# Attention blocks of two head groups taken in turn, with both groups' operands on chip

### Which function is being tuned?

```python
def attention_a(x):                      # x: 2048 x 256, after a layer norm; 16 heads of 16
    q, k, v = heads(x @ Wq), heads(x @ Wk), heads(x @ Wv)
    scores = (causal(q @ k.T) + slope[h] * (j - i)) / sqrt(16)
    return softmax(scores) @ v @ Wo + bo

def attention_b(x):                      # keys and values through a latent of 64
    k_lat = (x @ wk_w + wk_b) @ wkl_w + wkl_b
    v_lat = (x @ wv_w + wv_b) @ wvl_w + wvl_b
    q, k, v = heads(x @ wq_w + wq_b), up(k_lat), up(v_lat)
    return softmax(causal(q @ k.T) / sqrt(16)) @ v @ wo_w + wo_b

x = x + attention_a(layernorm(x))
x = x + experts(layernorm(x))            # 64 experts, 8 of them for each token, and a shared one
x = x + attention_b(layernorm(x))
x = x + experts(layernorm(x))
```

### What does the change do?

The blocks are taken in another order: those of groups 0 and 1 in turn, then those of groups 2 and 3 in turn, with blocks of one or two units at both ends. The operands of groups 0 and 1 are both loaded while the projections run (in attention a, blocks (0, 3) and (1, 3) come a little later); those of group 2 are loaded once (0, 3) is scored, those of group 3 once (1, 3) is scored. `Kp[0]` gets memory of its own; `contextT` keeps two blocks instead of four. The staging tiles of the projections lie in other places, in two sets. ScalarE now waits for the staging tiles' stores before its first exponential. VectorE waits, before the first reduce of a block, for the last block with the same b, which is now often the block just before. One load of expert weights is issued after the token rows are out and the routing products are done, not after the shared expert's products.

```diff
-BLOCKS = [(g, b) for g in range(G) for b in (UP if g < G - 1 else DOWN)]
+BLOCKS = [(0, 0), (1, 0), (0, 1), (1, 1), (0, 2), (0, 3), (1, 2), (1, 3),
+          (2, 3), (2, 2), (3, 3), (3, 2), (2, 1), (3, 1), (2, 0), (3, 0)]
+LAST_OF = {g: [b for of, b in BLOCKS if of == g][-1] for g in range(G)}
+LATE_LOADS = ({2: (0, 3), 3: (1, 3)}, {})
+NEXT_LOADS = {6: 2, 8: 3}
...
         elif kind == "turn":
...
-            if item[2] == NB - 2 and 1 <= g < G - 1:
-                loaded[g + 1] = max(turned[item[1:]], scored_group.get(g - 1, dve)) + LOAD
...
-            if p == 1 and j == T - 1:
-                scored_group[g] = pe
+            if p == 1 and g < 2 and (b, j) == (LAST_OF[g], T - 1):
+                loaded[g + 2] = pe + LOAD
...
-        contextT = tile("contextT", [P, 2, KC, S], F32R, core)
-        Kp[0] = contextT[:, 0, :, :]
+        Kp[0] = tile("Kp0", [P, 2, S], F32R, core)
+        contextT = tile("contextT", [P, 2, 2, KC, QB], F32R, core)
...
+            sp.wait_ge(rows_out, 16 * NB * (f + 1))
+            sp.wait_ge(routed, NB * (f + 1))
+            load_weights(EARLY)
             sp.wait_ge(shared_product, NSHARED * (f + 1))
-            load_weights(EARLY)
-            sp.wait_ge(rows_out, 16 * NB * (f + 1))
             load_weights(EARLY + 1)
...
                 load_fresh(0)
+                load_fresh(1)
                 for place in range(NB):
...
-                    load_group(0, slice(b * QB, (b + 1) * QB), first_in[b])
+                    for g in range(2):
+                        if (g, b) not in LATE_LOADS[layer].values():
+                            load_block(g, b)
...
-                for g, b in BLOCKS:
+                for i, (g, b) in enumerate(BLOCKS):
                     n = block_no(layer, g, b)
                     s = g % 2
+                    if i in LATE_LOADS[layer]:
+                        load_block(*LATE_LOADS[layer][i])
                     sp.wait_ge(max_free, layer * MU + mu_of["turn", g, b] + 1)
...
                     sp.wait_ge(neg_in, 64 * (n + 1))
-                    if (g, b) == (0, 1):
-                        for stage in range(NSTAGE[layer]):
-                            sp.wait_ge(part_out[stage], parts_out[layer][stage])
-                        load_fresh(1)
-                        load_group(1, slice(0, S), ops_in[1])
-                    if b == NB - 2 and 1 <= g < G - 1:
-
-                        sp.wait_ge(qk_product, sq_exp(layer, g - 1, NB - 1, T - 1, 1) + 1)
-                        load_group(g + 1, slice(0, S), ops_in[s ^ 1])
+                    if i in NEXT_LOADS:
+                        of = NEXT_LOADS[i]
+                        if of == 2:
+                            for stage in range(NSTAGE[layer]):
+                                sp.wait_ge(part_out[stage], parts_out[layer][stage])
+                        sp.wait_ge(qk_product, sq_exp(layer, of - 2, LAST_OF[of - 2], T - 1, 1) + 1)
+                        load_group(of, slice(0, S), ops_in[of % 2])
...
-                            if bn >= NB:
-                                before = max(n for n in range(bn) if BLOCKS[n % len(BLOCKS)][1] == b)
-                                dve.wait_ge(neg_done, before + 1)
+                            same = [n for n in range(bn) if BLOCKS[n % len(BLOCKS)][1] == b]
+                            if same:
+                                dve.wait_ge(neg_done, same[-1] + 1)
```

More of the change, by code:

```diff
@@ L43 @@
 UP, DOWN = list(range(NB)), list(range(NB))[::-1]
-BLOCKS = [(g, b) for g in range(G) for b in (UP if g < G - 1 else DOWN)]
+BLOCKS = [(0, 0), (1, 0), (0, 1), (1, 1), (0, 2), (0, 3), (1, 2), (1, 3),
[3 more added lines that the diff above has]
+NEXT_LOADS = {6: 2, 8: 3}
 NP = 3
 FILL = 256
-NSTAGE, NSTAGE_HEAD = (8, 6), 4
+NSTAGE = (8, 6)
 NMAX, NPV = 3, 1
@@ L157, in core_plan @@
     uses = scored = 0
-    reduced, turned, loaded, scored_group = {}, {}, {0: 0.0, 1: 0.0}, {}
+    reduced, turned, loaded = {}, {}, {0: 0.0, 1: 0.0}
     exps, products, summed, contexts_at = {}, {}, {}, {}
@@ L472, in build @@
         bias_rows = tile("bias_rows", [P, 3, E], F32, attend)
[L474 to L477, removed]
         routing = ExitStack()
-        tile("routing_head", [P, 2 * KC, S], F32, routing)
+        tile("routing_head", [P, KC, S], F32, routing)
         xn_route = tile("xn_route", [P, T, E], F32, routing)
+        plain_xT = tile("plain_xT", [P, KC, S], F32, routing)
         row_keys = [tile("row_keys0", [P, HT, NEXP], F32, routing)]
@@ L486, in build @@
         pre = ExitStack()
+        tile("first_queries", [P, 2, S], F32R, pre)
         xn_project = tile("xn_project", [P, T, E], F32, pre)
+        tile("first_operands", [P, 2, 2, S], F32R, pre)
         whole = ExitStack()
@@ L491, in build, with stages @@
         xT = tile("xT", [P, 2, 2, KC, QB], F32R, pre)
[L492 to L496, removed]
-        w_raw = tile("w_raw", [P, NWB], F32, pre)
[L498 to L501, removed]
-        w_post_raw = tile("w_post_raw", [P, KC * E], F32, pre)
+        tile("first_keys", [P, 2, S], F32R, pre)
+        w_raw = tile("w_raw", [P, NWB], F32, pre)
+        part_hi, part_lo = ([], []), ([], [])
+        def stages(layer, count, stack):
+            for _ in range(count):
+                i = len(part_hi[layer])
+                part_hi[layer].append(tile(f"part_hi{layer}{i}", [P, QB], F32R, stack))
+                part_lo[layer].append(tile(f"part_lo{layer}{i}", [P, QB], F32R, stack))
+        unsplit = ExitStack()
+        stages(1, NSTAGE[1] // 2, unsplit)
+        unsplit.close()
+        w_hi = tile("w_hi", [P, NWA], F32R, pre)
+        w_lo = tile("w_lo", [P, NWA], F32R, pre)
+        w_post_raw = tile("w_post_raw", [P, KC * E], F32, pre)
+        second = ExitStack()
+        lat = tile("lat", [P, QB], F32, second)
+        mid = tile("mid", [P, 2, KC, QB], F32, second)
+        stages(1, NSTAGE[1] - NSTAGE[1] // 2, second)
+        second.close()
         cut = tile("cut", [P, P], F32, pre)
@@ L507, in build @@
         fill = tile("fill", [S // FILL, FILL], F32R, pre)
-        for i in range(NSTAGE_HEAD, max(NSTAGE)):
-            part_hi.append(tile(f"part_hi{i}", [P, QB], F32R, pre))
-            part_lo.append(tile(f"part_lo{i}", [P, QB], F32R, pre))
+        stages(0, NSTAGE[0], pre)
         pre.close()
@@ L616, in build @@
         part_out = [sem(f"part_out{i}") for i in range(max(NSTAGE))]
+        fresh_in = [sem(f"fresh_in{i}") for i in range(2)]
         ops_in = [sem(f"ops_in{i}") for i in range(2)]
-        first_in = [sem(f"first_in{b}") for b in range(NB)]
+        first_in = [[sem(f"first_in{g}{b}") for b in range(NB)] for g in range(2)]
         max_product = sem("max_product")
@@ L795, in ring_base @@
             return f * len(range(slot, GATHERS, NRING))
-        def turned(t, part, order=UP):
-            return lambda i: t[:, part, i % KC, order[i // KC] * QB:(order[i // KC] + 1) * QB]
         LAT_OF = {"VL": slice(0, DL), "KL": slice(DL, 2 * DL)}
@@ L899, in load_fresh @@
                         sp.dma_start(Kp[s][row + ROW_MAX[layer]:row + ROW_MAX[layer] + 2, :, :].bitcast(F32), ones_in)\
-                            .then_inc(ops_in[s], 16)
+                            .then_inc(fresh_in[s], 16)
                         if layer == 0:
                             sp.dma_start(Qp[s][row + ROW_BIAS:row + ROW_BIAS + 2, :, :].bitcast(F32), ones_in)\
-                                .then_inc(ops_in[s], 16)
+                                .then_inc(fresh_in[s], 16)
                 def load_group(g, cols, done):
@@ L920, in attention, with load_block @@
                     sp.wait_ge(const_out, 16 * (2 + 2))
+                def load_block(g, b):
+                    load_group(g, slice(b * QB, (b + 1) * QB), first_in[g][b])
                 load_fresh(0)
+                load_fresh(1)
                 for place in range(NB):
@@ L928, in attention @@
                         m = int(name[1])
-                        for part, place_of in zip((part_hi, part_lo), places):
+                        for part, place_of in zip((part_hi[layer], part_lo[layer]), places):
                             to = dst[m * P:(m + 1) * P, place_of, b * QB:(b + 1) * QB]
@@ L1255, in attention @@
                                 act.wait_ge(part_out[stage], before)
-                            high_part(u, part_hi[stage][:, :], project_bias(layer, name))
+                            high_part(u, part_hi[layer][stage][:, :], project_bias(layer, name))
                         elif name in ("VM", "KM"):
@@ L1265, in attention @@
                 wait_all_freed(act, core_unit[layer])
+                for stage in range(NSTAGE[layer]):
+                    act.wait_ge(part_out[stage], parts_out[layer][stage])
                 for item in plan:
@@ L1287, in attention @@
                         act.wait_ge(max_product, mu + 1)
-                        act.activation(turned(contextT, 0)(item[1] * KC + item[2]), max_banks[mu % NMAX][:, :], ACT.Copy)\
```

(22 more changed lines are left out.)

### What does the profiler show before the change?

The page is one execution under the profiler, slowest core; times in us unless marked ns, Lnnn a source line. Parts: engine busy times, 40 slices in busy tenths (PEclk is TensorE's granted clock), DMA queues, the critical chain, the costliest instruction groups (busy, mean ns, idle before and its releaser), DMA issues.

```text
span 1984.7 us, 36352 instructions
## 1 busy us (share of the span) xinstructions
PE 1696.0 (85%) x12410; PEld 1049.8 (53%) x12410; DVE 1439.1 (73%) x3081; ACT 1116.3 (56%) x1975; POOL 679.5 (34%) x764
## 2 busy tenths in 40 slices
PE   6899999999778799987798999999997787999910
PEld 5445454445456677774344454544455566777710
DVE  5678989887387765885547889898764778558843
ACT  2155757567456677763233557575573576776610
POOL 6000101001157556545650101010012574664466
PEclk9778989889789999998885879897898898999965
DMA  6540211200075656665753103040001655666643
GB/s 230 173 68 2 40 29 32 36 1 4 11 278 159 184 172 198 209 195 188 230 189 50 27 2 65 2 64 2 1 8 52 240 173 176 190 202 202 201 150 118
DMA packets 127905, 225.94 MB, mean 114 GB/s; under 512 B 15364, under 2 KB 91028, under 8 KB 123444
## 3 DMA queue, kind: packets, MB, share of 16 engines
q1 hardware_dynamic: 103152, 156.49, 26.1%
q0 software_dynamic: 24576, 67.14, 12.5%
HBM read 124.20 MB, written 98.84 MB: 112 GB/s over the span
## 4 chain that ended last, share of the span: by engine, by line
PE 56%; DVE 13%; DMA 11%; issue 7%; POOL 7%; ACT 3%; SPq 1%; DVEq 0%; ACTq 0%; POOLq 0%
PE late_banks L1646 14%; PE late_banks L1604 11%; PE exp_banks L1632 8%; PE late_banks L1449 6%; PE exp_banks L1466 5%; POOL ring_t L1037 4%; DMA ring_t<-token_rows,index_t 4%; DMA expert_rows<-outs_t 3%; DVE chunk_max_t L2055 3%; DVE inter_t L1936 3%; DMA ring_t<-expert_rows,rows_of_t 2%; POOL ring_t L1032 2%; PE late_banks L1482 2%; PE late_banks L1424 2%; PE late_banks L1610 2%
## 5 line engine op out<-in xcount | busy, mean ns | idle before, releaser
L1275 ACT ACTIVATE probs_t<-exp_banks 128x1024 f32<-128x1024 f32 (+3 forms) x640 | 538.9, 896 | 328.9 <-PE exp_banks L1632 326.6
L2055 DVE TENSOR_REDUCE chunk_max_t<-late_banks 128x1 f32<-128x512 f32 (+1 forms) x960 | 602.0, 683 | 102.3 <-PE late_banks L1604 85.8
L1117 POOL TENSOR_SCALAR_AFFINE_SELECT probs_t<-probs_t 128x512 f32<-128x512 f32 x128 | 81.3, 636 | 801.3 <-ACT probs_t L1275 801.3
L1646 PE MATMUL late_banks<-probs_t,values_t 128*32 128x512 f32 (+3 forms) x2560 | 324.0, 581 | 10.7 <-POOL probs_t L1117 9.9
L1449 PE MATMUL late_banks<-tokensT_t,fetched_t 128*128 x2048 | 301.5, 293 | 10.9 <-ACT fetched_t L1186 5.3
L1037 POOL DMA_INDIRECT ring_t<-expert_rows,rows_of_t x256 | 244.0, 953 | 188.6 <-DVE x_sb_t L1954 128.9
L1032 POOL DMA_INDIRECT ring_t<-token_rows,index_t x256 | 248.7, 972 | 139.8 <-PE late_banks L1424 82.4
L1936 DVE TENSOR_TENSOR inter_t<-late_banks,silu_t 64x256 f32<-64x256 f32 x512 | 217.5, 425 | 90.1 <-ACT silu_t L1203 79.1
L1449 PEld LDWEIGHTS late_banks<-tokensT_t,fetched_t 128*128 128x128 f32 x2048 | 257.5, 198 | 41.6 <-issue 22.5
L1604 PE MATMUL late_banks<-contextT_t,Qp_t 50*128 50x512 f32 (+7 forms) x640 | 234.3, 511 | 7.9 <-DVE values_t L2024 2.1
L1466 PE MATMUL exp_banks<-fetched_t,inter_t 64*128 64x128 f32 x2048 | 187.7, 303 | 44.8 <-DVE inter_t L1936 42.7
(11 more groups left out here) (225 smaller groups left out, 1858.5 us busy)
## 6 DMA issues: line engine op xcount, KB each, us to landing
expert_rows<-outs_t SPq DMA_DIRECT2D x256, 256.0 KB
weights_t<-in_experts SPq DMA_DIRECT2D x8, 1728.0 KB, 13.9
Qp_t<-q_rows SPq DMA_DIRECT2D x12, 768.0 KB
weights_t<-in_experts SPq DMA_DIRECT2D x4, 2112.0 KB, 9.9
q_rows<-part_hi_t SPq DMA_DIRECT2D x16, 512.0 KB, 3.5
k_rows<-part_hi_t SPq DMA_DIRECT2D x16, 512.0 KB, 4.6
Kp_t<-k_rows SPq DMA_DIRECT2D x8, 768.0 KB
q_rows<-part_lo_t SPq DMA_DIRECT2D x16, 256.0 KB, 5.1
```

What stands on the lines that cost most here:

```text
L1275: act.activation(probs[:, e % NP, 2 * p:2 * p + 2, off:QB], exp_banks[sq % 2][:, :, off:QB], ACT.Exp, scale=D ** -0.5).then_inc(exp_done, 1)
L1646: last = pe.matmul(pv_banks[n % NPV][32 * h:32 * h + 32, off:QB], values[:, j, GH * g + h, :], probs[:, e % NP, h, off:QB], start=(j == 0) ...
L2055: op = dve.tensor_reduce(chunk_max[:, b, p, chunk_row(r), chunk_col(b, r, c)], bank[:, 0:n].rearrange("q (p k) -> q p k", p=len(parts)), A ...
```

### What were the times without the change?

| | before |
|---|---|
| time, median of 3 runs | 1982.83 us |
| the profiled execution: time, span | 1987.28 us, 1984.7 us |
| TensorE busy | 1696.0 us, 85% of the span |
| VectorE busy | 1439.1 us, 73% |
| ScalarE busy | 1116.3 us, 56% |
| GpSimd busy | 679.5 us, 34% |
| mean granted TensorE clock | 0.88 |

### What happened to the run time?

Change in run time: +1.2%.

The changed kernel took 2007.05 us (median of 10 runs, 1998.4 to 2046.53), the kernel before 1983.70 us beside it (median of 10 runs, 1975.82 to 1991.86). The ratio is 1.0121, with a 95% interval of 1.0082 to 1.0161: the change made the kernel slower by some 23 us. The profiled execution took 2006.78 us with a span of 2004.7 us; the granted clock was 0.884 in the mean, as good as before.

What follows compares the result with a forecast made beforehand. Getting maxima ahead of scores, with TensorE doing little in the first group, was taken to cost some 35 us per attention. Two attentions at -6 - 3 + 4 give -10 us: 1973 us, between 1945 and 1998 us.

Steps and rivals of the forecast that it cites:

- the gain in the order: First groups of each attention: a block of the other group goes between, so waiting in each step shrinks, 6 us won.
- The lead of the maxima over the scores: Start of each attention: stays four units (nine scored, thirteen reduced), so most of the 35 us spent building it stay.
- The end: Last projections of an attention: one block's projections overlap two small blocks instead of one, 3 us of 7.8 us idle won.
- The start: First maxima rows of each attention: issued behind the projections' stores and the other group's loads, 4 us lost.
- The other side: Both attentions: first rows delayed 10 us each, lead costs unchanged, only the end's 3 us gained: 1997 us; slower had chance 0.25.
- The loads of groups 2 and 3: Later loads within attention: should be hidden behind blocks of seven units; no cost in us was given.

### Why was the prediction wrong?

**The step that failed** was the gain in the order. The lead of the maxima over the scores stays, the prediction said, but the waiting in each step shrinks by 6 us in each attention, because a block of the other group can go between. It did not shrink, and the order is the main cause of the slowdown. With the same memory, waits and times of loading, the old order took 1.0051 of the time before (1.0023 to 1.0079) and the new one 1.0121 (1.0082 to 1.0161): the order alone costs some 14 of the 23 us (an estimate from the two ratios, good to about 10 us). The old order with the old loads in the new memory, with all the other edits, took 0.9998 (0.9972 to 1.0024), so the other edits cost nothing that shows. In the half of attention in which 6 us were to be won, from the first exponential of block (0, 0) to that of (1, 3), each attention lost 7.1 us in the mean of eight stretches against eight, good to about 5 us. In attention b of the two kernels, the pauses of the exponentials between one block and the next, the first wait included, add up to 98.8 us before and 99.0 us after. In either order a block whose maxima have only just been formed starts some 6 us after its last reduce, and the small blocks of the other group stood in that position themselves: (1, 1), put in between, began 5.8 us after its own last reduce.

**What was overlooked** is what the small blocks did in their old place. Blocks (1, 0) and (1, 1) came after (0, 3), their maxima were ready 34.3 and 20.6 us ahead, and they took 25.5 us, 8.5 us a unit, with a granted clock of 1.00. At the start there is no larger block behind which their maxima could be formed, and there the same two blocks lengthen the way to (0, 2) from 56.0 to 88.7 us in the mean, by 10.9 us a unit. These 7.2 us more are all that this half of the order loses; the other steps up to (1, 3) come out even. The counting had taken units alone, nine scored against thirteen reduced instead of six against ten, and so the same lead of four. With the new order for groups 0 and 1 alone, and most of their loads in attention a put later, the ratio was 1.0069 (1.0041 to 1.0096).

The prediction looked for this price in waiting. The traces show it in TensorE's busy time: at the start of attention a, the two blocks bring 232 more matmul records, with 34.7 us of busy time and 0.3 us of idle time, at a clock of 0.77, while 236 records took 26.4 us in the old place at 1.00. The same score matmul took 601 ns in the mean there and 468 ns in the old place. The start ran at such a clock before the change too (0.76, 604 ns), so the blocks were moved from a fast stretch into a slow one. Why the clock is granted lower at the start, whether from the pauses of the stream or otherwise, was not tried; nor was another merging of the streams for the same order.

**The end** was counted as 3 us won. The last step did become shorter, from the last block's first exponential to the last sum 24.7 us instead of 29.1 us in the mean. But the two small blocks of group 2 that were moved there took 38.6 us instead of 25.5 us, and from block (1, 3) on each attention lost 2.9 us in the mean, good to about 3 us. With the new order for groups 2 and 3 alone, and the old loads, the ratio was 1.0028 (1.0006 to 1.0050). The sign was wrong.

**The start** was counted as 4 us lost in each attention, by rows that land behind stores and loads. In attention a the first wait did grow, by 8.3 us (10.9 to 19.2 us); in attention b, whose start got such loads as well, it did not (8.3 and 7.5 us). Put into the old order, the early loads made the ratio 1.0051, some 10 us, but the first wait is not where they cost it: attention a took 478.4 us with them and 476.6 us without. The traces point to the stretch ahead of attention b, where the blocks are loaded during the projections: 507.3 us in the mean with such loads and 501.7 us without. So the size of this term was near and its place was not. Taking most of the early loads out of attention a in the new order gave the first exponential 6.7 us after the first block's maxima and made attention a 12.9 us shorter in the trace, but left the ratio at 1.0116 (1.0076 to 1.0155); those of attention b were still in it, and the new order of groups 0 and 1 without any early load was not run. How the 23 us divide between order and loads is therefore open within about 10 us. The 6.28 us that the prediction quotes belong to the last store that SyncE waits for; four more stores follow it.

**The other side** was put at 1997 us, by delayed first rows. The kernel did come out slower, and by more, but mainly by the order, which that case took to cost what it did.

**The loads of groups 2 and 3** were said to be hidden. Among TensorE's waits in attention a of the changed kernel, listed down to 0.5 us, none is for them, so this held.

One figure in the prediction is read a little low: at the later rate of 10.2 us a unit the first six units cost 37.7 us too much, not 35. Nothing hangs on it.

### What carries over to other kernels?

Where a stage must stay ahead of another, look at which work each item hides behind, not only at how far ahead it has to be: here two small blocks behind a large one cost 25.5 us, and the same two at the start of the list 32.7 us. Before reordering, take the time from item to item out of the trace and price each kind of neighbour separately, over several traces if there are any: the first pair of traces showed 35.1 us. Look also at whether an item's price is idle time or longer instructions; here it was the second. And a wait that has grown visibly in the new trace (13.2 us) is not yet the cause: taking it away left the time where it was.

### What did the runs show of the hardware that had not been expected?

Small rows issued 4.55 us earlier landed only 1.25 us earlier, since the stores ahead of them on the same queue were not done: 6.00 us from the last issue to the landing instead of 2.70 us. In both kernels they landed 0.72 us after the last of these stores.

The time of one and the same kernel goes with the mean granted clock of the execution. The kernel with the new order and a lighter start took 1995.00 us at a clock of 0.887 and 2024.86 us at 0.867, and the new order spreads wider than the old one (1995.0 to 2024.86 us over 11 runs, against 1976.16 to 1995.62 us over 10 of the old order in the same memory). What makes the clock differ from one execution to the next, no run here shows.
